# Reciprocal roots on VectorE, stores on two issuers and an earlier weight mix in the token stage of a language-model tower

### What is the reference?

```python
tok = wte[input_ids]                                   # (16, 512, 192)
Q = _ln(tok, ln_w, ln_b) @ W_proj.T;  V = tok @ W_val.T   # 8 heads of 64
upd = einsum('bhip,bhiq->hpq', Q[:, :, :-2], V[:, :, 2:]) / denom
trace = 0.99 * trace0 + 0.1 * upd
h = (Q shifted by one) @ trace @ W_out.T
h = h + attention(layernorm(h), w_qkv, w_out)          # 12 heads of 16
# the MLP's weights are masked and mixed: C0 = sum over 3 x 3 of alpha_e[i] * alpha_r[j] * mask_ij
h = h + (gelu(layernorm(h) @ (w_fc * C0).T + b0) @ (w_proj * C1).T + b1)
```

### What was edited?

The powers on GpSimd become ten chained VectorE steps a round: a bit-pattern seed and three Newton steps. GpSimd's gathers then run without a break, behind the constants. `lnxb` is loaded straight from `wide`, and SyncE issues eight stores and GpSimd the other eight. The coefficient rooms are cleared at the very start of VectorE's program; mix steps 0 to 3 stand ahead of the trace, 4 to 8 behind it, all in the token stage. SyncE's first load of the attention stage waits for the first four stores.

```diff
         def mix_start(dve):
-
             dve.wait_ge(d_al, 32)
-            dve.wait_ge(g_mask, 12)
+
             for i in range(3):
                 step(dve, dve.tensor_scalar(a[:, 3 * i:3 * i + 3], ar[:, :], ae[:, i:i + 1], None, ALU.mult))
-            step(dve, dve.memset(c0[:, :, :], 0.0))
-            step(dve, dve.memset(c1[:, :, :], 0.0))
-            step(dve, dve.memset(c0b[:, :], 0.0))
-            step(dve, dve.memset(c1b[:, :], 0.0))
+            dve.wait_ge(g_mask, 12)
...
                 sp.wait_ge(a_ln, 2 * NG)
-                for b in range(B):
-                    if b == B // 2:
-                        sp.wait_ge(d_lnx[0], 64)
-                        sp.dma_start(lnxb[:, :, 1:S], lnx_d[0, :, :, 0:S - 1]).then_inc(d_x, 16)
+                sp.dma_start(lnxb[:, :, 1:S], lnx[:, :, 0:S - 1]).then_inc(d_x, 16)
+                for b in range(B // 2):
                     sp.dma_start(lnx_d[b, :, :, :], lnx[:, :, b * S:(b + 1) * S]).then_inc(d_lnx[b // 4], 16)
...
-                for r in range(NR):
-                    for g in (2 * r + 3, 2 * r + 4):
-                        if g < NG:
-
-                            wait(pool, gath[g % 4], 64 * (g // 4))
-                            for t in range(4 * g, 4 * (g + 1)):
-                                gather(t, gath[g % 4])
-                        if g % 2:
-
-                            pool.wait_ge(v_var, r + 1)
-                            pool.tensor_tensor(rstd[r % 2][:, :], ve[r % 2][:, :], half[:, :],
-                                               ALU.pow).then_inc(p_rstd, 1)
+                pool.wait_ge(d_idx, 16)
+                for t in range(TS):
+                    if t % 4 == 0:
+                        wait(pool, gath[t // 4 % 4], 64 * (t // 16))
+                    pool.indirect_dma_start(out=tok[:, t, :], out_offset=None, in_=wte,
+                                            in_offset=bass.IndirectOffsetOnAxis(ap=idx[:, t:t + 1], axis=0)
+                                            ).then_inc(gath[t // 4 % 4], 16)
...
+                pool.wait_ge(a_ln, 2 * NG)
+                for b in range(B // 2, B):
+                    pool.dma_start(lnx_d[b, :, :, :], lnx[:, :, b * S:(b + 1) * S]).then_inc(d_lnx[b // 4], 16)
...
+                def deviations(r, k):
+
+                    y = rstd[k]
+                    dve.wait_ge(v_var, r + 1)
+                    dve.tensor_scalar(y[:, :].bitcast(I32), ve[k][:, :].bitcast(I32), -0.5, float(RSQRT_SEED),
+                                      ALU.mult, ALU.add).then_inc(v_rs, 1)
+                    for i in range(NEWTON):
+                        dve.wait_ge(v_rs, RSQRT_STEPS * r + 3 * i + 1)
+                        dve.tensor_tensor(newt[:, :], y[:, :], y[:, :], ALU.mult).then_inc(v_rs, 1)
+                        dve.wait_ge(v_rs, RSQRT_STEPS * r + 3 * i + 2)
+                        dve.scalar_tensor_tensor(out=newt[:, :], in0=newt[:, :], scalar=-0.5, in1=ve[k][:, :],
+                                                 op0=ALU.mult, op1=ALU.mult).then_inc(v_rs, 1)
+                        dve.wait_ge(v_rs, RSQRT_STEPS * r + 3 * i + 3)
+                        dve.scalar_tensor_tensor(out=y[:, :], in0=newt[:, :], scalar=1.5, in1=y[:, :],
+                                                 op0=ALU.add, op1=ALU.mult).then_inc(v_rs, 1)
...
                     variances(r + 1, k_next)
+                    deviations(r + 1, k_next)
...
                 mix_start(dve)
+                for ij in range(4):
+                    mix(dve, ij)
                 dve.wait_ge(t_m, 3)
                 dve.scalar_tensor_tensor(out=trace[:, :, :], in0=trace_ps, scalar=UPDATE, in1=t0[:, :, :],
                                          op0=ALU.mult, op1=ALU.add).then_inc(c_m, 1)
-                for ij in range(3):
+                for ij in range(4, 9):
                     mix(dve, ij)
...
             store_h0(0)
+            sp.wait_ge(d_lnx[0], 64)
             load_x(1)
...
-            for ij in range(3, 5):
-                mix(dve, ij)
             for i in range(2):
                 norm(0, i)
             for i in range(2):
                 normalise(0, i)
             for c in range(2):
                 z_low(0, c, bank=6 + c)
-            for ij in range(5, 8):
-                mix(dve, ij)
             middle(0, 0)
-            mix(dve, 8)
             middle(0, 1)
```

More of the change, by code:

```diff
@@ L79 @@
 MIX_STEPS = 17 + 9 + 1
+RSQRT_SEED = 0x5F3759DF
+NEWTON = 3
+RSQRT_STEPS = 1 + 3 * NEWTON
 def wait(eng, sem, value):
@@ L161, in step, with mix_rooms @@
             dve.wait_ge(v_mix, chain[0])
+        def mix_rooms(dve):
+            for room in (c0[:, :, :], c1[:, :, :], c0b[:, :], c1b[:, :]):
+                step(dve, dve.memset(room, 0.0))
         def mix_start(dve):
             dve.wait_ge(d_al, 32)
-            dve.wait_ge(g_mask, 12)
             for i in range(3):
                 step(dve, dve.tensor_scalar(a[:, 3 * i:3 * i + 3], ar[:, :], ae[:, i:i + 1], None, ALU.mult))
-            step(dve, dve.memset(c0[:, :, :], 0.0))
-            step(dve, dve.memset(c1[:, :, :], 0.0))
-            step(dve, dve.memset(c0b[:, :], 0.0))
-            step(dve, dve.memset(c1b[:, :], 0.0))
+            dve.wait_ge(g_mask, 12)
             step(dve, dve.tensor_scalar(ema[:, :], a[0:C, :], em[:, 0:1], None, ALU.mult))
@@ L209, in tower @@
             rstd = [sb(f"rstd{k}", [P, 8], F32, ph) for k in range(2)]
+            newt = sb("newt", [P, 8], F32, ph)
             zero = sb("zero", [P, D], F32, ph)
@@ L230, in tower @@
             v_var = sem("v_var")
-            p_rstd = sem("p_rstd")
+            v_rs = sem("v_rs")
             v_xn = sem("v_xn")
@@ L281, in _ @@
             def _(pool):
[L282 to L292, removed]
                 pool.memset(ident[:, :], 0.0).then_inc(g_const, 1)
                 pool.memset(keeps[:, :], 1.0).then_inc(g_const, 1)
+                pool.memset(half[:, :], -0.5).then_inc(g_const, 1)
                 pool.memset(lnxb[:, :, 0:1], 0.0).then_inc(g_const, 1)
@@ L355, in _ @@
                 dve.memset(bcol[:, :, :], 0.0).then_inc(v_ch, 1)
+                mix_rooms(dve)
                 dve.wait_ge(v_ch, 3)
@@ L382, in variances @@
                     dve.tensor_scalar(ve[k][:, :], mv[k][:, :, 1], EPS, None, ALU.add).then_inc(v_var, 1)
+                def deviations(r, k):
[12 more added lines that the diff above has]
+                                                 op0=ALU.add, op1=ALU.mult).then_inc(v_rs, 1)
                 def normalise(r, k):
-                    dve.wait_ge(p_rstd, r + 1)
+                    wait_apart(dve, v_rs, RSQRT_STEPS * (r + 1), passed)
                     for i in range(2):
@@ L402, in _ @@
                 variances(0, 0)
+                deviations(0, 0)
                 pair(0, 0, 1, 0)
```

### What does the profiler show before the change?

One profiled execution on the slowest core, in us unless ns is written; L12 is line 12 of the kernel. 1 busy time (PEld: TensorE's weight loads), 2 busy tenths in 40 slices (PEclk: granted clock), 3 DMA queues, 4 the chain that ended last, 5 costly groups with the idle time before them and its releaser, 6 DMA issues. The chain is left out here.

```text
span 1332.0 us, 21491 instructions
## 1 busy us (share of the span) xinstructions
PE 1186.9 (89%) x6516; PEld 668.2 (50%) x6516; DVE 930.3 (70%) x1917; ACT 723.9 (54%) x991; POOL 432.7 (32%) x375
## 2 busy tenths in 40 slices
PE   2668557999999999999999999999999879999998
PEld 1667421434444344444444444444433368888888
DVE  3444768887877777677778787777775157777763
ACT  0444210666666566566566666666666654444552
POOL 6871424212112022021120211202201047777774
PEclk9998655999999999899999999999999989999999
DMA  6224243132242332413314224133132022222211
GB/s 166 69 65 147 90 118 107 39 117 74 79 122 59 98 102 64 120 50 93 112 55 119 82 70 128 53 98 108 49 96 90 13 83 72 71 71 71 89 66 36
DMA packets 96340, 113.58 MB, mean 85 GB/s; under 512 B 14321, under 2 KB 82640, under 8 KB 96272
## 3 DMA queue, kind: packets, MB, share of 16 engines
q1 hardware_dynamic: 93200, 106.53, 26.7%
q0 software_dynamic: 3072, 6.30, 1.8%
HBM read 66.37 MB, written 44.04 MB: 83 GB/s over the span
## 5 line engine op out<-in xcount | busy, mean ns | idle before, releaser
L941 DVE TENSOR_REDUCE mx<-ps 128x1 f32<-128x512 f32 x768 | 514.5, 687 | 162.8 <-PE ps L1066 146.7
L842 ACT ACTIVATE wide<-ps 128x1024 f32<-128x1024 f32 x384 | 382.6, 1025 | 85.8 <-PE ps L1083 82.8
L1096 PE MATMUL ps<-wide,kaug 128*32 128x512 f32 x1536 | 204.6, 608 | 1.1 <-ACT wide L842 1.1
L758 POOL TENSOR_TENSOR rest<-x,part 96x1024 f32<-96x1024 f32 x32 | 68.3, 2133 | 300.2 <-ACT part L823 300.2
L1066 PE MATMUL ps<-k_even,q_even 96*128 96x512 bf16 x384 | 156.7, 413 | 8.8 <-DVE mx L941 8.5
L1066 PE MATMUL ps<-wide 96*128 96x512 bf16 x384 | 148.4, 388 | 11.6 <-DVE mx L941 10.9
L1328 ACT ACTIVATE wide<-ps,b 128x512 f32<-128x512 f32 x96 | 67.8, 706 | 113.4 <-PE ps L1390 106.0
L750 POOL TENSOR_TENSOR rstd<-ve,half 128x2 f32<-128x2 f32 x32 | 24.0, 751 | 322.5 <-DVE ve L915 322.4
L1390 PE MATMUL ps<-zc,w0c 128*128 128x512 f32 x480 | 119.1, 401 | 6.5 <-PEq L1263 3.7
L1300 POOL TENSOR_TENSOR act_lo<-wide,act_hi 128x512 fp32r<-128x512 f32 x96 | 120.9, 1295 | 0.0
L1400 PE MATMUL ps<-w1c,act_hi 128*128 128x384 f32 x384 | 112.8, 362 | 8.9 <-DVE h L1357 5.2
(11 more groups left out here) (147 smaller groups left out, 1764.7 us busy)
## 6 DMA issues: line engine op xcount, KB each, us to landing
parts_d<-part SPq DMA_DIRECT2D x48, 384.0 KB, 3.4
wide<-parts_d SPq DMA_DIRECT2D x288, 64.0 KB, 2.4
q_even<-parts_d SPq DMA_DIRECT2D x144, 64.0 KB, 2.6
k_even<-parts_d SPq DMA_DIRECT2D x144, 64.0 KB, 2.6
lnx_d<-wide SPq DMA_DIRECT2D x16, 384.0 KB, 5.2
h_d<-h SPq DMA_DIRECT2D x16, 384.0 KB, 2.4
y_d<-z_or_y SPq DMA_DIRECT2D x16, 384.0 KB, 2.7
lnxb<-lnx_d SPq DMA_DIRECT2D x16, 383.2 KB, 3.9
```

What stands on the lines that cost most here:

```text
L758: pool.tensor_tensor(rest[:, 2 * w:2 * w + 2, :], x[:, 2 * w:2 * w + 2, :], part[0][:, 2 * w:2 * w + 2, :], ALU.subtract).then_inc(p_rest, 1)
L842: act.activation(E[:, u % 2, s % 4, :, :], ps[:, 2 * (s % 2):2 * (s % 2) + 2, :], ACT.Exp, scale=SCALE).then_inc(a_exp, 1)
L941: dve.tensor_reduce(mx[:, k % NT, k // NT:k // NT + 1], ps[:, 4 + k % 2, :], AX_X, ALU.max).then_inc(v_mx, 1)
L1096: last = pe.matmul(ps[32 * j:32 * j + 32, 6, :], kaug[par][:, t, 4 * (u // 2) + j, :], E[:, u % 2, j, i, :], start=(t == 0), stop=(t == NT ...
```

### How long did it take before?

| what | us |
|---|---|
| time, median of 3 runs (lowest, highest) | 1332.11 (1331.16, 1334.7) |
| profiled execution, its span | 1333.7, 1332.0 |
| busy: TensorE, VectorE, ScalarE, GpSimd | 1186.9, 930.3, 723.9, 432.7 |
| last of 64 gathers over | 96.3 |
| stores of `wide` issued by SyncE, with the load of `lnxb` among them | 115.51 to 136.81 |
| first work of the attention stage | 137.46 |
| mix steps 0, 1, 2 (in the token stage) | 0.9, 1.2, 1.2 |
| mix steps 4, 5, 6, 7, 8 (in the attention stage) | 1.9, 2.3, 1.8, 2.4, 6.6 |
| input `rest` of the second middle part complete | 165.4 |
| first exponential of attention begins | 231.30 |

### What was expected?

The first 180 us were taken as one serial ramp, its token loop set by GpSimd's gathers, with later loops bound by TensorE and VectorE. Savings of 15 + 4 + 5 = 24 to 25 us gave 1307.5 us, range 1300 to 1317.

### Faster or slower?

Run time went down by 2.3%.

The changed kernel takes 1302.19 us (median of 4 runs, 1300.54 to 1304.7) against 1332.61 us before (4 runs, 1331.16 to 1334.7): ratio 0.977, 95% interval 0.975 to 0.979, so 30.4 us less. It lies inside the forecast range and 5 us under the forecast.

What follows compares the result with a forecast made beforehand.

Steps and rivals of the forecast that it cites:

- Token loop: Token stage: gathers end near 84 us, VectorE rounds take about 9 us, last accumulation near 101.5 us instead of 116.4.
- The roots' ten chained 128x8 steps: Token stage, VectorE: ten chained steps for the roots cost about 2.7 us a round.
- What ends the token stage: Token stage's end: VectorE's mix steps 4 to 8, 110 to 122 us, come last; next stage starts 15 us sooner.
- strongest rival: Token stage's end: VectorE's mix slows GpSimd's stores to 5 us or more each; stage ends near 142 us, time 1338 us.
- Attention's ramp: Start of attention: 4 us from the first z and about 5 us more from the second z.
- The first term: Start of attention: without two mix steps first on VectorE, the first z comes 4 us sooner.
- The second term: Start of attention: second middle part no longer waits for mix step 8, powers are free; about 5 us more.
- The loop: Loops behind the first 180 us: bound by TensorE and VectorE and left alone, so no gain counted.
- two stretches: First 180 us: 15 us from the token stage's earlier end, then 4 and 5 us at attention's start.

### Why the time fell by 30 us, and where the prediction was right and wrong

**The main cause** is the reciprocal root taken off GpSimd. The gathers are a chain of their own on GpSimd, 1.25 us each, and a power of 1.68 us stood in it for seven of the eight rounds of tokens. With the powers put back alone, VectorE's code kept in its place, the last accumulation came at 114.3 us instead of 98.8 and the kernel took 1318.4 us instead of 1302.2: 16 us of the 30. The second cause, 11 us, was not foreseen: the place of VectorE's loop code. The kernel before with 60 idle instructions ahead of VectorE's program, and nothing else changed, ran in 1318.6 us instead of 1330.1. The third, 6 us, is the weight mix moved out of attention's start: with it put back the way from the stage's start to the first exponential was 93.8 us instead of 88.1. Against them stands a loss of some 3 us from the stores given to GpSimd. 16 + 11 + 6 - 3 is 30, the change measured; the parts are differences of separate runs, each good to a few us, so that they add up exactly is chance. (With the powers on GpSimd the last accumulation came at 113.4, 114.3 and 116.4 us in three traces.) Clearing the coefficient rooms early had nothing to give: before the change VectorE sat idle for 7.1 us behind it, ahead of the trace. Loading `lnxb` straight did not shorten the issue either.

**Token loop: right in kind, 2.7 us too cautious.** The forecast was that gathers without powers end near 84 us, that VectorE, starting at 23 us, works through its rounds at 9 us each, and that the last accumulation comes near 101.5 us. They ended at 83.4 and 98.8. VectorE started at 22.0 us, took 8.3 us a round over its first four, had caught up with the gathers by 65 us and then waited 0.6 to 1.5 us for each half round of them, so in the end the gathers, 10 us a round, set the time. The roots' ten chained 128x8 steps were put at 2.7 us, from a row of nine other small steps at 2.36 us; they ran from 87.10 to 89.08, 2.0 us.

**What ends the token stage: wrong mechanism, nearly the right number.** The forecast let both issuers be done early and made the mix on VectorE the last, at 122 us. VectorE's mix behind the trace took 11.2 us, as forecast (11.5), and was over at 118.2 us, and SyncE's issue at 116.8, but the stage was left at 123.61. With the mix moved out again and VectorE done at 110.9 us, the stage still lasted until 124.6. With all stores on SyncE it ended at 120.4, right behind SyncE's last issue at 119.7. GpSimd had handed over its eight stores by 103.3 us and yet left 20 us later. What it waited for is the landing of its own stores: the last of the eight landed at 120.37 us and the next stage began 3.24 us behind that. With the mix moved out again the two times were 121.38 and 124.62, with the powers put back 138.21 and 141.46: 3.24 and 3.25 us. SyncE does not wait in this way: its own last store landed at 125.3 us, after the stage's end, and with all stores on SyncE at 123.6 against 120.4. The wait itself has no row and is read from these times. So half the stores on a second issuer, which the forecast booked as harmless, cost 3.2 us in the trace; with SyncE alone the kernel took 1297.5 us. The DMA engines were 95% to 100% busy from 117 to 137 us before and about 99% from 103 to 115 after (0.7 in the last 4 us), so a second issuer had next to no transfer time to win. The loss that the forecast named as its strongest rival, 5 us or more for each of GpSimd's stores, did not come: the eight took 5.1 us together.

**Attention's ramp: 9 us forecast, 5.7 measured.** The first term held: the first z was complete 13.2 us into the stage before and 9.1 after, 4.1 us (forecast 4). The second term, 5 us for the second z, brought 1.6. Its second middle part did start 7.7 us sooner into the stage, but it then ran together with a GpSimd subtraction and took 2.60 us instead of 0.69; and the powers and the last products of the mix still stood between it and z, 9.1 us instead of 7.2. So the failed term is this 5 us: the forecast counted the wait that was removed and let the engines behind it run as before.

**The loop: a term that the sum did not have.** The forecast said that the loops are left alone, and took that from the source. The program did not leave them alone: VectorE's attention loop of 293 instructions stood 81 instructions further on. Before, VectorE stalled 2.9 to 3.1 us at four jumps back and the transfers that fetch code, 20 packets between 425 and 825 us, recurred in every turn; after, there are neither. The first to the 14th store of `y` took 684.9 and 687.4 us in the two programs with stalls, and 673.6 to 674.5 us in the five without, whatever the token stage did. A shift by 60 or 81 instructions cured it and one by 256 did not, which fits the place within a block of code whose size divides 256. The Trainium skill bears on this ("Runtime: NRT & Kernel Launch", section "Instruction fetch mechanics"): it describes code streamed by the sequencer's own DMA queue into a small memory, and warns that a taken branch whose target has left the window must wait for a fetch. With that rule the traces agree, with 3.0 us a stall as the measured price. It gives 16 KiB as the fetched block; the packets on the queue that recurred were of 8 KB each (0.16 MB in 20), single ones several us apart, and there the measurement decides. The runs do not tell a block of 256 instructions from one of 128.

Of 3.0 us a stall only a part shows in the time directly: TensorE waited 1.5 us. Before, the four sequences with a stall took 54.3 to 54.4 us, one of them 57.2, and the ones between 53.1 to 53.2; the changed kernel's take 52.5 to 52.8. In the one of 57.2 TensorE's granted clock fell to half for 6.8 us, from 2.6 us behind the start of the stalled reduction at 548.5 us. So a stalled sequence costs 1.6 us, once 4.5, and the one behind it 0.6: over the eight that is 11.7 us, of which the other five sequences took 0.7 back. In the changed kernel with 175 idle instructions the four stalled sequences took 54.9 to 57.4 us, with half clock in two of them, and there the 13 sequences lost 13.5 us.

**The rest of the two traces' difference is the clock of one execution.** The stretch from the last loop sequences to the MLP took 54.0 us in the changed kernel's trace, 58.4 before and 56.5 to 56.7 in the others. It goes with TensorE's granted clock: in the stretch of some 18.7 us from the 15th to the 16th store of `y` it was 0.82 in all six other traces and 1.00 in the changed kernel's, where it took 16.1 us; before the change the 14th to the 15th store also had 0.95 (36.1 us) where all others had 1.00 (34.5). So these 4.4 us belong to the two profiled executions (the changed kernel's is the fastest of its four) and not to the change: the traces with the changed roots and only stores or mix altered had 0.82 too.

**What stays open.** The MLP took 257.7 to 260.3 us, and goes neither with the stalls nor with the token stage; why was not traced. Nor was the block of code measured, or which engine each instruction queue serves.

**The number was partly luck.** The forecast had 24 to 25 us in two stretches, and the traces gained 19.6 there: the stage end was put 2 us too early and the ramp counted 3 us too high. The 11 us of the loop, which it did not know of, outweighed this, and the time came out 5 us under it. Without them the time would have been near 1313 us, as far off and still in the range.

### What carries over to other kernels?

Look at what an engine does between the steps that pace it: 1.7 us of arithmetic in a chain of gathers cost 16 us in all, and ten tiny steps, 2.0 us a round, on an engine with room still left it waiting for the gathers. Before giving work to a second issuer, check that issue and not the DMA engines is the limit, and what that issuer waits for when the stage ends: here GpSimd waited for its stores to land. When an unchanged loop changes its time, look for idle time by "issue" at the jump back and for instruction transfers inside the loop, and move the loop by a few dozen idle instructions before believing any other story.

### What was not expected of the hardware?

- A jump back of VectorE over 293 instructions cost 3.0 us or nothing, by the place of the loop: 2.92 to 3.26 us at eight jumps in two programs, none in the five others. In 13 sequences it made 11 us, 0.8% of the kernel.
- GpSimd left a stage 20 us after handing over eight stores of 384 KB, 3.24 or 3.25 us behind the landing of the last of them in three traces. SyncE's leave came 0.65 us behind its last issue, and its own last store landed 3.2 us after the stage's end, 3.3 us before the change.
- An in-place add on 96x288 elements on VectorE took 5.34 us beside a GpSimd memset of 5.21 us, and 0.37 us in the token stage of the same trace, with GpSimd idle. This pair is what moving the mix avoided at attention's start.
